# Two GpSimd layer norms as two wide passes with spread operands, and new places in the order of work

## The diff under test

The two norms that GpSimd scales are done over all four tiles at once. The first pass subtracts the mean and the second multiplies by the root, each on 512 columns, with the statistic (one value per row and tile) spread over the 128 columns. The second pass waits for the first. `done` counts two instead of four for these norms, and those who wait for them wait for two. VectorE also waits, before the first tile of each head, for the split of the last batch's maxima of that group to have read them. All tables of places have new numbers; the starts of the batches are as before.

```diff
@@ places, cut to some of the tables @@
 SCORES = {
-    ("A", 0): (-0.66015625, 0.9453125, 0.982421875, 1.876953125),
+    ("A", 0): (-1.1484375, -0.529296875, 0.55078125, 5.1484375),
...
-    ("A", 7): (7.7265625, 8.158203125, 9.572265625, 10.86328125),
+    ("A", 7): (4.796875, 9.271484375, 9.666015625, 11.669921875),
...
 WEIGHTS = {
-    ("A", 0): (8.732421875, 8.748046875, 8.904296875, 9.544921875),
+    ("A", 0): (8.8671875, 9.228515625, 9.271484375, 9.666015625),
...
 WHEN_SP = {
-    "load_x": -15.375, "load_adj": -12.9375, "turn": -10.375, "keep": -4.25, "stack": -0.875, "mask": 1.0625,
-    "mrow0": 5.375, "mrow1": 14.375, "load_adj1": 19.8125, "lstack": 29.8125, "save": 55.9375, "store": 58.875,
+    "load_x": -20.9375, "load_adj": -15.4375, "turn": -11.125, "keep": -9.75, "stack": -5.6875, "mask": -0.25,
+    "mrow0": 3.75, "mrow1": 9.6875, "load_adj1": 22.375, "lstack": 28, "save": 51.6875, "store": 59.0625,
 }
 WHEN_POOL = {
-    "split0": 7.447265625, "split1": 13.123046875, "ln1_roots": -13.861328125, "q_affine": -13.494140625,
-    "q_part0": -13.0859375, "q_part1": -10.640625, "q_part2": -8.037109375, "combine_a": 25.1953125,
-    "ln2_roots": 25.86328125, "add_up": 26.765625, "lnf_roots": 30.71484375, "x1_bias": 41.197265625,
-    "l_parts": 35.068359375, "combine_b": 47.697265625, "x2_roots": 48.88671875, "x3_roots": 52.322265625,
-    "out_roots": 63.384765625,
+    "split0": 13.435546875, "split1": 15.53515625, "ln1_roots": -12.04296875, "q_affine": -10.46484375,
+    "q_part0": -9.98828125, "q_part1": -8.880859375, "q_part2": -2.26953125, "combine_a": 28.259765625,
+    "ln2_roots": 28.349609375, "add_up": 28.490234375, "lnf_roots": 30.34765625, "x1_bias": 38.98046875,
+    "l_parts": 36.306640625, "combine_b": 46.82421875, "x2_roots": 46.865234375, "x3_roots": 56.205078125,
+    "out_roots": 68.357421875,
 }
 X_PE = {
-    "m0": 7.22265625, "oa0": 18.751953125, "m1": 13.587890625, "oa1": 22.6015625, "yT": 24.81640625,
-    "w2": 26.98828125, "x1T": 29.107421875, "lsd": 30.060546875, "proj": 32.48046875, "ob": 42.4921875,
-    "xT2": 45.181640625, "xT3": 51.556640625,
+    "m0": 6.654296875, "oa0": 19.4765625, "m1": 13.28515625, "oa1": 23.158203125, "yT": 24.857421875,
+    "w2": 26.626953125, "x1T": 30.1640625, "lsd": 30.681640625, "proj": 32.771484375, "ob": 43.26953125,
+    "xT2": 45.185546875, "xT3": 53.546875,
 }
@@ the norms @@
-            def __init__(self, name, roots=4):
+            def __init__(self, name, roots=4, passes=NT):
...
-                self.done = steps(name + "_done", NT)
+                self.passes, self.done = passes, steps(name + "_done", passes)
...
             def scale_here(self, pool, b, src, dst):
                 pool.wait_ge(self.root.sem, self.root.upto(b, 2))
-                for t in range(NT):
-                    pool.tensor_scalar(dst[:, t, :], src[:, t, :], self.mv[:, t, 0:1], self.rs[:, t:t + 1],
-                                       ALU.subtract, ALU.mult).then_inc(self.done.sem, 1)
+                over_row = [P, NT, D]
+                pool.tensor_tensor(dst[:, :, :], src[:, :, :], self.mv[:, :, 0:1].broadcast_to(over_row),
+                                   ALU.subtract).then_inc(self.done.sem, 1)
+                pool.wait_ge(self.done.sem, self.done.upto(b, 1))
+                pool.tensor_tensor(dst[:, :, :], dst[:, :, :], self.rs[:, :].rearrange("p (t a) -> p t a", a=1).broadcast_to(over_row),
+                                   ALU.mult).then_inc(self.done.sem, 1)
...
-        ln1, ln_out, ln_g = (Norm(name, roots=2) for name in ("ln1", "ln_out", "ln_g"))
+        ln1, ln_out = (Norm(name, roots=2, passes=2) for name in ("ln1", "ln_out"))
+        ln_g = Norm("ln_g", roots=2)
@@ top, on VectorE @@
                 if kind == "A":
                     if i == 0 and k == 0:
                         dve.wait_ge(b0_done.sem, b0_done.upto(b, 1))
+                    if i == 0 and b:
+                        dve.wait_ge(m_v.sem, m_v.upto(TURN_RANK[f"m{k // GROUP}", b - 1], 2))
```

More of the change, by code:

```diff
@@ L55 @@
[L55 to L60, removed]
+    ("A", 0): (-1.1484375, -0.529296875, 0.55078125, 5.1484375),
+    ("A", 1): (3.5546875, 3.654296875, 3.93359375, 4.798828125),
@@ new lines @@
+    ("A", 2): (-0.93359375, 1.037109375, 2.4140625, 4.8828125),
+    ("A", 3): (-0.201171875, 1.884765625, 2.2890625, 5.16015625),
+    ("A", 4): (0.56640625, 2.619140625, 8.236328125, 10.41796875),
+    ("A", 5): (-0.21484375, 0.169921875, 1.88671875, 3.638671875),
+    ("A", 6): (3.029296875, 9.166015625, 10.29296875, 10.984375),
+    ("A", 7): (4.796875, 9.271484375, 9.666015625, 11.669921875),
+    ("B", 0): (32.958984375, 33.2109375, 33.412109375, 33.5546875),
+    ("B", 1): (34.97265625, 35.013671875, 35.029296875, 35.392578125),
@@ L61 @@
+    ("B", 2): (37.25390625, 37.369140625, 37.79296875, 38.625),
+    ("B", 3): (38.755859375, 38.771484375, 39.759765625, 39.900390625),
+    ("C", 0): (45.69921875, 45.71484375, 45.857421875, 45.94921875),
+    ("D", 0): (54.453125, 55.00390625, 55.25, 55.798828125),
 }
 LEAKY = {
-    ("B", 0): 33.912109375, ("B", 1): 35.134765625, ("B", 2): 38.1875, ("B", 3): 40.41796875,
-    ("C", 0): 45.927734375, ("D", 0): 55.7421875,
+    ("B", 0): 34.921875, ("B", 1): 35.45703125, ("B", 2): 38.73046875, ("B", 3): 40.259765625, ("C", 0): 46.5234375,
@@ L65 @@
+    ("D", 0): 56.646484375,
 }
 EXPS = {
[L67 to L72, removed]
+    ("B", 0): (35.314453125, 35.427734375, 35.66015625, 35.705078125),
@@ L73 @@
+    ("B", 1): (35.849609375, 36.1875, 37.203125, 38.794921875),
+    ("B", 2): (39.595703125, 39.611328125, 40.421875, 40.4375),
+    ("B", 3): (40.546875, 40.8046875, 41.05859375, 41.349609375),
+    ("C", 0): (46.8984375, 47.2890625, 47.3046875, 47.69921875),
+    ("D", 0): (57.669921875, 58.712890625, 59.77734375, 59.87109375),
 }
 WEIGHTS = {
-    ("A", 0): (8.732421875, 8.748046875, 8.904296875, 9.544921875),
-    ("A", 1): (9.154296875, 9.560546875, 9.681640625, 9.822265625),
-    ("A", 2): (13.955078125, 14.03515625, 14.29296875, 14.37109375),
@@ L78 @@
[L78 to L89, removed]
+    ("A", 0): (8.8671875, 9.228515625, 9.271484375, 9.666015625),
+    ("A", 1): (9.556640625, 10.19140625, 10.455078125, 10.80859375),
+    ("A", 2): (14.5078125, 15.1171875, 15.642578125, 15.900390625),
+    ("A", 3): (15.03515625, 15.90234375, 16.62890625, 16.64453125),
@@ new lines @@
+    ("A", 4): (17.6171875, 17.6328125, 17.71484375, 17.85546875),
+    ("A", 5): (18.099609375, 18.490234375, 18.83203125, 18.84765625),
+    ("A", 6): (18.9453125, 18.9921875, 19.20703125, 19.22265625),
+    ("A", 7): (20.970703125, 21.642578125, 21.82421875, 21.83984375),
+    ("B", 0): (36.15625, 36.171875, 36.869140625, 37.23046875),
+    ("B", 1): (38.517578125, 38.82421875, 39.404296875, 39.419921875),
+    ("B", 2): (40.546875, 40.8203125, 40.849609375, 41.732421875),
+    ("B", 3): (41.17578125, 41.19140625, 41.748046875, 42.169921875),
@@ L90 @@
+    ("C", 0): (47.494140625, 49.044921875, 49.083984375, 49.64453125),
+    ("D", 0): (59.1640625, 59.1796875, 59.974609375, 59.990234375),
+    ("F", 0): (25.65625, 25.671875, 26.30078125, 26.31640625),
 }
 HEAD_VALUES = {
[3 rows of a table removed]
[3 rows of a table added]
 }
 ROW_VALUES = {
-    ("C", 0): (49.20703125, 49.787109375, 49.802734375, 49.818359375),
-    ("D", 0): (58.95703125, 59.544921875, 60.455078125, 60.470703125),
+    ("C", 0): (49.158203125, 49.64453125, 49.923828125, 49.939453125),
+    ("D", 0): (59.638671875, 59.98828125, 60.00390625, 60.01953125),
@@ L99 @@
 }
 RESULTS = {
-    "A0": 17.619140625, "A1": 22.263671875, "B": 42.138671875,
+    "A0": 17.546875, "A1": 22.583984375, "B": 42.935546875,
 }
 WHEN_SP = {
-    "load_x": -15.375, "load_adj": -12.9375, "turn": -10.375, "keep": -4.25, "stack": -0.875, "mask": 1.0625,
-    "mrow0": 5.375, "mrow1": 14.375, "load_adj1": 19.8125, "lstack": 29.8125, "save": 55.9375, "store": 58.875,
+    "load_x": -20.9375, "load_adj": -15.4375, "turn": -11.125, "keep": -9.75, "stack": -5.6875, "mask": -0.25,
+    "mrow0": 3.75, "mrow1": 9.6875, "load_adj1": 22.375, "lstack": 28, "save": 51.6875, "store": 59.0625,
@@ L106 @@
 }
 WHEN_POOL = {
[4 rows of a table removed]
-    "out_roots": 63.384765625,
[4 rows of a table added]
+    "out_roots": 68.357421875,
 }
 WHEN_DVE = {
-    "ln1_stats": -16.25, "bias0": -10.388671875, "group_a0": 18.673828125, "group_a1": 22.455078125,
-    "ln2_stats": 22.85546875, "mlp": 26.6328125, "bias1": 29.576171875, "group_b": 42.677734375,
-    "x2_stats": 42.982421875, "attend2": 49.748046875, "attend3": 60.13671875,
+    "ln1_stats": -16.408203125, "bias0": -11.4921875, "group_a0": 20.1953125, "group_a1": 22.93359375,
+    "ln2_stats": 23.349609375, "mlp": 26.80078125, "bias1": 30.3828125, "group_b": 43.115234375,
@@ L118 @@
+    "x2_stats": 44.107421875, "attend2": 49.896484375, "attend3": 60.7734375,
 }
 X_PE = {
-    "m0": 7.22265625, "oa0": 18.751953125, "m1": 13.587890625, "oa1": 22.6015625, "yT": 24.81640625,
```

(19 more changed lines are left out.)

## The program it belongs to

```python
def _layernorm(x, axis=-1, eps=1e-05):
    m = jnp.mean(x, axis=axis, keepdims=True)
    v = jnp.var(x, axis=axis, keepdims=True)
    return (x - m) / jnp.sqrt(v + eps)

# layer 0: 8 heads of 16 columns, queries = keys = values
normed = layer_norm(x, gamma1, beta1)
qkv = normed.reshape(b_, n_, H, HD).transpose(0, 2, 1, 3)
scores = jnp.einsum('bhqd,bhkd->bhqk', qkv, qkv) * scale
attn = jax.nn.softmax(jnp.where(mask, scores, -jnp.inf), axis=-1)
out = jnp.einsum('bhqk,bhkd->bhqd', attn, qkv)
x = x + out.transpose(0, 2, 1, 3).reshape(b_, n_, d_)
y = layer_norm(x, gamma2, beta2)
L0 = x + jax.nn.gelu(y @ W1 + b1, approximate=False) @ W2 + b2
# layer 1: 4 heads, logits leaky_relu(l_src[i] + l_dst[j]), softmax over adj == 1, times h = x @ W.T + b
# layers 2 and 3: scores leaky_relu(einsum('bid,bjd->bij', hidden * a, hidden)),
#   chosen by adj == 1 (2, 3 and 4 would choose other vectors a), softmax, times hidden

x = _layernorm(x + L0(x, adj))
x = _layernorm(x + L1(x, adj))
x = _layernorm(x + L2(x, adj))
x = _layernorm(x + L3(x, adj))
```

## The kernel as it stood

| what | before |
|---|---|
| time, median of 3 | 1372.62 us (1371.81 to 1379.21) |
| profiled execution | 1377.98 us, span 1376.1 us |
| TensorE matmuls busy | 1245.9 us (91%) |
| VectorE busy | 1040.2 us (76%) |
| ScalarE busy | 1064.0 us (77%) |
| GpSimd busy | 603.3 us (44%), 858 instructions |

### Profiler output for the unedited kernel

How to read it: one execution, slowest core, us unless ns; L and a number is a source line. 1 busy time by engine, 2 the same in 40 slices (tenths; PEclk the granted TensorE clock), 3 DMA queues, 4 the chain that set the end, 5 groups by cost and what they waited for, 6 DMA issues and landing times. The chain is left out here.

```text
span 1376.1 us, 27364 instructions
## 1 busy us (share of the span) xinstructions
PE 1245.9 (91%) x8871; PEld 724.0 (53%) x8974; DVE 1040.2 (76%) x2977; ACT 1064.0 (77%) x2257; POOL 603.3 (44%) x858
## 2 busy tenths in 40 slices
PE   0577899999999999999999999999999999988854
PEld 0123354656556565556565565655555655645642
DVE  5564768888887878888888878798888888464832
ACT  0045687979898897979798988979797989887742
POOL 5235162735536372637355363726374233242221
PEclk9999999999999999999999999999999999999986
DMA  4655442425152242514353532524252501010000
GB/s 100 129 93 96 101 56 67 96 67 105 48 107 65 79 92 64 97 39 98 67 105 48 110 63 78 93 63 94 39 101 64 100 18 48 3 47 2 17 16 9
DMA packets 145745, 95.83 MB, mean 70 GB/s; under 512 B 72128, under 2 KB 129088, under 8 KB 145600
## 3 DMA queue, kind: packets, MB, share of 16 engines
q1 hardware_dynamic: 145600, 94.03, 33.8%
HBM read 63.84 MB, written 14.68 MB: 57 GB/s over the span
## 5 line engine op out<-in xcount | busy, mean ns | idle before, releaser
L838 DVE CUSTOM_DVE_ANT_0 spill<-S,bias 128x512 bf16<-128x512 f32 x512 | 337.6, 685 | 110.0 <-PE S L1048 107.6
L705 ACT ACTIVATE PT<-T 128x512 f32<-128x512 f32 x512 | 286.8, 595 | 74.0 <-PE T L1066 39.3
L848 DVE CUSTOM_DVE_ANT_0 Y<-S,bias 128x512 f32<-128x512 f32 x384 | 257.4, 688 | 89.4 <-PE S L1048 58.6
L685 ACT ACTIVATE Y<-Y 128x512 f32<-128x512 f32 x384 | 274.6, 717 | 13.4 <-DVE Y L856 13.2
L707 ACT ACTIVATE PT<-T 128x512 f32<-128x512 f32 x384 | 217.3, 591 | 55.3 <-PE T L1077 54.1
L1048 PE MATMUL S<-stR,stL 96*128 96x512 bf16 x512 | 194.6, 399 | 59.4 <-DMA stR<-query_parts 53.0
L1077 PE MATMUL T<-identf,Y 128*128 128x128 f32 x1536 | 230.7, 279 | 15.1 <-ACT Y L685 6.8
L1077 PEld LDWEIGHTS T<-identf,Y 128*128 128x128 f32 x1536 | 179.9, 142 | 112.2 <-issue 46.8
L856 DVE SCALAR_TENSOR_TENSOR Y<-Y 128x2052 f32<-128x2052 f32 x96 | 222.4, 2317 | 1.8
L1065 PE MATMUL T<-stR,stL 99*128 99x512 bf16 x512 | 197.9, 387 | 6.0 <-issue 2.0
L1066 PE MATMUL T<-mask,identh 128*128 128x512 bf16 x409 | 156.9, 384 | 0.0
(11 more groups left out here) (130 smaller groups left out, 1860.7 us busy)
## 6 DMA issues: line engine op xcount, KB each, us to landing
adji<-in_adj SPq DMA_DIRECT2D x16, 1024.0 KB, 5.8
adjj<-in_adj SPq DMA_DIRECT2D x16, 1024.0 KB, 5.9
stL<-query_parts SPq DMA_DIRECT2D x96, 128.0 KB, 4.7
stR<-query_parts SPq DMA_DIRECT2D x96, 128.0 KB, 7.3
query_parts<-qT SPq DMA_DIRECT2D x16, 384.0 KB, 6.3
xin<-in_x SPq DMA_DIRECT2D x16, 256.0 KB, 3.5
layer_result<-x SPq DMA_DIRECT2D x16, 256.0 KB, 7.8
out<-xo SPq DMA_DIRECT2D x16, 256.0 KB, 2.4
```

Source lines behind the costliest of these rows:

```text
L685: act.activation(y, y, ACT.Exp, bias=Y[n % 2][:, i, N:N + 1], scale=-1.0, accum_out=total).then_inc(s_exp, 1)
L705: act.activation(dst, src, ACT.Exp, scale=D0 ** -0.5).then_inc(s_weighed, 1)
L838: dve.tensor_tensor_reduce(out=spill[:, n % NT, :], in0=src, in1=bias0[b % 2][:, i, :], scale=1.0, scalar=-3e38, op0=ALU.add, op1=ALU.max, ...
L848: dve.tensor_tensor_reduce(out=Y[r % 2][:, i, 0:N], in0=src, in1=bias1[b % 2][:, rows, :], scale=-1.0, scalar=3e38, op0=ALU.add, op1=ALU.m ...
```

## Forecast, written ahead of the run

TensorE was taken to bound the kernel outside its ends. From 1372.6 us, 4.4 us came off (1.4 us for two norms on the path, 3 us for the new places), giving 1368 us, between 1355 and 1383 us.

## On the chip

About level: a run takes 0.37% more time than it did.

The changed kernel takes 1377.36 us (median of 12 runs, 1373.85 to 1384.36) against 1373.15 us (12 runs, 1369.18 to 1379.21) before on the same chips. The ratio is 1.0037, with a 95% interval of 1.0021 to 1.0053: slower by 4 to 5 us, where 1368 us was forecast. The profiled execution has a span of 1378.5 us, 2.4 us more than that of before.

What follows compares the result with a forecast made beforehand.

Steps and rivals of the forecast that it cites:

- TensorE bounds the middle: From 246 to 1148 us TensorE is busy for 894.3 of 902 us, leaving 7.7 us to win.
- the two wide passes save time: GpSimd's norms: two passes of 1.27 us replace 3.2 us, saving about 0.7 us each; two on the path, 1.4 us.
- the new places win about 3 us: Earlier stacked query parts and more room before the first weights win 3 us, from TensorE's middle idle and the fill.
- a new order hardly changes the drain: In the drain, 49.8 us idle, the exposed waits are chains of one batch that a new order hardly shortens.
- The way to a slower time that was named: VectorE's maxima split delays first scores or mask rows: 1 us in each of 14 full batches, 1386 us; slower 0.22.

Runs made afterwards that it cites:

- the run with the copy beside the chain: Kernel before with the layer-1 mask conversion done a second time, four score tiles later than right behind the first: 1375.34 us, ratio 1.0013.

## Afterwards

### Why the prediction was wrong

**What cost the time.** The changed kernel took 1377.4 us, 1.0037 of the kernel before, where 1368 us was forecast: it lies in the stated range of 1355 to 1383 us, but slower and not faster. The main cause of the loss is one number in the table of VectorE's places. It put a second mask conversion (int32 to bf16, 2048 columns, 1.2 us) close behind the statistics of the norm of x2 (what layer 1 hands to layer 2), one score tile after the first. GpSimd's short steps of that norm ended only when such a conversion did: the root of the variance, 1.04 us by itself, took 2.9 to 3.05 us in ten of twelve full batches, ScalarE scaled x2 late, and TensorE waited 1.7 to 1.9 us at the transpose of x2. In the one full batch of the same execution in which the second conversion came too late to meet the chain, the root took 2.02 us and TensorE waited 0.83 us. With only that second conversion moved three score tiles later, and nothing else of the change touched, the kernel took 1364.3 us in place of 1377.4 us, 0.9946 of the kernel before, so faster than it. The reverse was shown in part: in the kernel before, a conversion repeated in that chain gave 1384.8 us, and repeated four score tiles later 1375.3 us. Of the 0.9 us per batch between these two, 0.37 us is the wait for x2, 0.2 us a wait at a score tile that VectorE reads later, and the rest stays open.

**That TensorE bounds the middle** was right, and it was the reason why so little was enough for a loss: before, it was busy for 99% of that stretch, so each microsecond of a new wait is a microsecond of the time unless the rest of the order gives it back.

**That the two wide passes save time** was right in direction and too small in size. A pass was costed at 1.27 us, by a product whose spread operand is a row; with a statistic spread over its row it took 1.04 us. A norm fell from 3.2 to 2.1 us; the first one, which is on the path, ended 0.9 us earlier. With the norms alone the kernel took 1368.7 us, 0.9972 of the kernel before (0.9956 to 0.9988), some 2 to 4 us less, where 1.4 us had been put into the sum for them. In the profiled executions a wait in the drain, behind a norm that ScalarE scales, also fell from 2.6 to 0.7 us, because a step of GpSimd in its chain was no longer lengthened; whether that holds in every execution was not tested.

**That the new places win about 3 us** is the step that failed. Against the kernel with the new norms and the old places they cost some 9 us (1.0037 / 0.9972 = 1.0065). The gain was read from the tables of the DMA queue, of GpSimd and of TensorE, and the table of VectorE was passed over. Apart from the conversions the new order is indeed better: with both conversions moved it ran in 1363.2 us, 5.5 us less than the norms alone. With the conversions as the change placed them, that gain was lost and the norms' too.

**That a new order hardly changes the drain** (the end, in which no new batch starts) holds roughly. In the profiles the time up to the first addition into cB, the step ahead of x2's norm that marks a batch here, fell by 1.4 us (206.6 to 205.2 us), the next twelve batches grew by 9.6 us (906.0 to 915.6 us), and what follows, the drain in the main, fell by 5.8 us (263.5 to 257.7 us). The sum is +2.4 us, the difference of the spans. With the norms alone that last part was 260.1 us, so over half of its 5.8 us belongs to the norms and 2.4 us to the order. The 1.4 us at the start is no finding: the first part differed by 4.4 us between the two kernels that differ only in the place of the repeated conversion.

**The way to a slower time that was named** had the right form, a stall of 1 us or more in each full batch, and the wrong place: it was sought in the new wait of VectorE for the split of the maxima, and at the mask rows. Neither shows up among TensorE's waits in the full batches. It had been worked out for 14 full batches, and there are twelve. The stall that came was 1.7 us, and a batch without a clock drop grew by 0.7 us only (75.6 to 76.3 us), because the new order also saves time elsewhere.

**The clock** was left out. Behind three of the ten waits of 1.73 to 1.87 us the granted clock went to half (1.2 GHz) for 3.4 us, and those batches took 78.0 us in place of 76.3 us: 3 x 1.7 = 5.1 us, over half of the 9.6 us of the middle. With waits of 0.83 us, or with none, no full batch showed it. A wait of 2.38 us at the same transpose, in the first of the twelve batches, had none behind it either, with a granted clock of 1.00 up to 230 us, so the length of the wait alone does not decide it. That the drops follow from the waits is read from their place right behind them and from their absence in the other kernels; it was not varied by itself. The profiled execution took 1380.3 us and the median was 1377.4 us, so the median may have fewer of them.

The hold itself agrees in the main with the Trainium skill, page "SBUF — State Buffer", section "Who interferes with whom": a tensor_scalar of VectorE can run in a two-port mode, and then takes the pair of ports that it shares with GpSimd for the whole instruction if it starts first, with GpSimd blocked altogether. The profile does not name the mode of the conversions. The traces agree in the blocking: in the x2 chain GpSimd's held step ends 0.03 to 0.09 us after the conversion does, and it grows by 0.9 to 1.0 us for each one that falls on it. They do not bear out that the first to start keeps the pair: the second conversion started 1.8 us after the root had, and the root still ended with it. The same section of the Trainium skill also says that an instruction of VectorE with two SBUF inputs contends with a GpSimd instruction that reads SBUF. The leaky step (a scalar_tensor_tensor of VectorE of 2052 columns, 2.3 us) bears it out: the root of `ln1`, which overlaps it in the changed kernel, took 2.92 us.

**The trace of before could have warned.** The same step of 128x4 elements (L325) stands in several groups of rows. For `ln_out` and the norm of the MLP it took 0.23 us, and for the others two to four times as much on average (mean ns in the second place behind the bar):

```profile
L325 POOL TENSOR_SCALAR ln_ve<-ln_mv 128x4 f32<-128x4 f32 x32 | 30.9, 967 | 39.3 <-DVE ln_mv L318 38.3
...
L325 POOL TENSOR_SCALAR ln_x_ve<-ln_x_mv 128x4 f32<-128x4 f32 x32 | 20.6, 645 | 204.1 <-DVE ln_x_mv L318 204.1
...
L325 POOL TENSOR_SCALAR ln_out_ve<-ln_out_mv 128x4 f32<-128x4 f32 x16 | 3.7, 233 | 179.9 <-DVE ln_out_mv L318 179.9
```

### What to carry to other kernels

When places are exchanged, look at what every engine runs during each short chain that the bounding engine waits for, also at engines that are not part of the chain: a 1.2 us conversion per batch on VectorE cost 10.8 us in one place and 1.4 us, which is within the noise, in another. A GpSimd instruction whose duration differs between batches, or from that of its like on other tiles, tells of such a hold, although the profile counts it as busy and not as waiting. The minimum, median and maximum of a line show it best (1036, 1038 and 3052 ns for the root of x2 and x3 here, with a mean of 1721 ns). Put wide VectorE instructions of this kind where GpSimd does nothing urgent.

### What was not expected of the hardware

- Spread operands are cheap on GpSimd: 512 columns with a statistic per row and tile took 1.04 us, and 1.27 us with a row spread over the tiles. Four instructions of 128 columns with two statistics each took 0.80 us apiece.
- Waits of TensorE of 1.73 to 1.87 us were followed by 3.4 us at 1.2 GHz three times in ten; one of 2.38 us was not.
- The hold goes both ways: in the run with the copy beside the chain, the conversion itself took 1.93 us in place of 1.2 us while GpSimd was at work.
